# An adaLN layer with two attentions on eight cores: score matmuls over 128 partitions, zero matmuls in the attention, shift rows and a bias trip moved

### What does this kernel compute?

```python
q = (q_in @ Wq.T + bq).reshape(B, S, H, D)
k = (k_in @ Wk.T + bk).reshape(B, S, H, D)
v = (v_in @ Wv.T + bv).reshape(B, S, H, D)
scores = jnp.einsum('bqhd,bkhd->bhqk', q, k) * scale
scores = jnp.where(causal[None, None], scores, -inf)
attn = jax.nn.softmax(scores, axis=-1)
ctx = jnp.einsum('bhqk,bkhd->bqhd', attn, v).reshape(B, S, E)
attn_out = ctx @ out_proj_w.T + out_proj_b
x1 = _layer_norm(x + attn_out, ln1_w, ln1_b)
...                       # gates, the two best of 8 experts, a last layer norm
expert_outputs = jnp.einsum('bsd,efd->bsef', x1, expert_w) + expert_b
```

### Which lines change?

`q_st` and `k_st` grow from 74 to 128 partitions, so that each score matmul contracts over 128. The new rows of q are zeros and those of k ones, set by memsets at the start (VectorE 12 heads of q, GpSimd the rest), which take the place of the DMA that wrote the rows of ones. Eight matmuls of zeros (128x128 by 128x512, "z") stand in the early attention, and the one after the first score stays. The first shift rows are turned after the third filling of maxima instead of the fourth, the fillings, scores and sums are reordered, and two builds of rows come one filling later. The round trip of the expert biases through DRAM is split: its store is issued after the second shift rows, its load and the experts' weights after the fifth instead of the fourth.

```diff
@@ -34,6 +34,7 @@
 HALF = N // 2
 TH = T // 2
 EB_ROWS = 64
+PAD_HEADS = 12
 EB_COLS = NE * C // EB_ROWS
 PAIRED = (1, 2)
 ON_TENSOR = (2, 3)
...
@@ -73,22 +74,25 @@
 
 
 ENDS = [(0, 2), (2, 2), (4, 4), (8, 2), (10, 2), (12, 2), (14, 2)]
+EXPERTS_AFTER = 4
 
 FILLINGS = []
 for _pair in range(PAIRS):
     for _u in range(UNITS):
         FILLINGS.append((_pair, _u))
         if _u == 0:
-            FILLINGS += [("end", _e) for _e, (_h, _n) in enumerate(ENDS) if _h + _n == 2 * _pair]
+            FILLINGS += [("end", _e) for _e, (_h, _n) in enumerate(ENDS) if _h + _n == 2 * _pair and _e > 0]
+        if _u == UNITS - 1 and _pair == 0:
+            FILLINGS.append(("end", 0))
 FILLINGS.append(("end", len(ENDS) - 1))
 PLACE = {what: n for n, what in enumerate(FILLINGS)}
 
 
-BUILT_AFTER = {(0, 1): 1, (0, 2): 2, (1, 1): 3}
+BUILT_AFTER = {(0, 2): 1, (1, 0): 2, (1, 1): 3}
 VALUES_AFTER = (0, 1)
 
 
-PATTERN = "ffffffffsssffssffssfsfsffwfsfwwfssfssfssfssfssfswfssfssfwsffsfssswfswswscsswssswswswwwww"
+PATTERN = "ffffffffssfzsfzssfzfzssfzsfzssfzfzwfwfwfsssfsfwssfsfsfsssfwfsfsfsssffssswsfswswssscwssswwswswwww"
 
 
 def attention_order():
...
@@ -97,6 +101,7 @@
         "s": ((g, k) for g in range(G) for k in range(BANKS)),
         "w": ((g, kb) for g in range(G) for kb in SUMS),
         "c": iter([(0, 0)]),
+        "z": iter([(0, 0)] * PATTERN.count("z")),
     }
     return [(kind,) + next(kinds[kind]) for kind in PATTERN if kind in kinds]
 
...
@@ -186,7 +191,7 @@
         rstd = [sb(f"rstd{k}", [P, T]) for k in range(NORMS)]
 
 
-        q_st, k_st = sb("q_st", [ROWS, H, N], BF16), sb("k_st", [ROWS, H, N], BF16)
+        q_st, k_st = sb("q_st", [P, H, N], BF16), sb("k_st", [P, H, N], BF16)
 
         pick = sb("pick", [P, 4, G, P], BF16)
         q_rows, k_rows = sb("q_rows", [P, G, N], BF16), sb("k_rows", [P, G, N], BF16)
...
@@ -287,7 +293,6 @@
                 sp.dma_start(vectors_sb[:], vectors.rearrange("(o n) -> o n", o=1).to_broadcast([P, VECTORS_N])).then_inc(vectors_in, 16)
                 sp.dma_start(late_sb[:], late).then_inc(late_in, 16)
                 sp.dma_start(ebs[:], eb).then_inc(eb_in, 16)
-                sp.dma_start(k_st[TERMS:ROWS], ones).then_inc(ones_in, 16)
                 sp.dma_start(mask_bf[:], mask).then_inc(mask_in, 16)
                 sp.dma_start(pick[:], picks).then_inc(pick_in, 16)
 
...
@@ -321,6 +326,8 @@
                         sp.dma_start(k_st[row, heads].rearrange("c h n -> c (h n)"),
                                      kD[:, :, heads].rearrange("d r h n -> (d r) (h n)")).then_inc(stack_in[g], 16)
 
+                sp.wait_ge(q_pad, 2)
+                sp.wait_ge(k_pad, 2)
                 stacks(0)
                 for e, (h, heads) in enumerate(ENDS):
                     for s in range(SHIFTS):
...
@@ -333,13 +340,13 @@
                                      neg[e][0:heads * T, s]).then_inc(shift_in[e], 16)
                     if e < G - 1:
                         stacks(e + 1)
-                    if e == G - 1:
-                        sp.dma_start(experts_sb[:], experts).then_inc(experts_in, 16)
-
+                    if e == 1:
                         sp.wait_ge(eb_step, 2 * PARTS - 1)
                         sp.dma_start(ebD.rearrange("s (p c) -> p s c", c=EB_COLS), eb_parts[:]).then_inc(eb_stored, 16)
+                    if e == EXPERTS_AFTER:
                         sp.wait_ge(eb_stored, 16)
                         sp.dma_start(eb_rows[:], ebD).then_inc(eb_rows_in, 16)
+                        sp.dma_start(experts_sb[:], experts).then_inc(experts_in, 16)
 
                 for n, (lo, hi) in ((2, (0, 2)), (3, (2, 3)), (4, (3, 4))):
                     sp.wait_ge(res_ready, n)
...
@@ -364,6 +371,8 @@
                 pool.wait_ge(vaug_zero, 1)
                 for k in range(2):
                     nc.gpsimd.memset(v_columns(k)[..., D:D + 1], 1.0).then_inc(vaug_ones, 1)
+
+                nc.gpsimd.memset(k_st[:, 0:H // 2], 1.0).then_inc(k_pad, 1)
                 pool.wait_ge(half_set, 1)
                 for h in range(2):
                     inverse_root(0, halves(h)[0], h + 1)
...
@@ -376,6 +385,8 @@
                 pool.wait_ge(early_in, 16)
                 nc.gpsimd.tensor_tensor(wo_g[:], wos, col(LNG).to_broadcast([P, C]), ALU.mult).then_inc(wo_g_ready, 1)
                 nc.gpsimd.tensor_tensor(wqs, wqs, ident, ALU.add).then_inc(wq_plus, 1)
+                nc.gpsimd.memset(k_st[:, H // 2:H], 1.0).then_inc(k_pad, 1)
+                nc.gpsimd.memset(q_st[:, PAD_HEADS:H], 0.0).then_inc(q_pad, 1)
 
                 pool.wait_ge(lnb_ready, 1)
                 pool.wait_ge(gate_rows_ready, 1)
...
@@ -684,7 +695,6 @@
 
                 pe.wait_ge(ident_bf_ready, 1)
                 pe.wait_ge(mask_in, 16)
-                pe.wait_ge(ones_in, 16)
 
                 def fill_maxima(pair, u):
 
...
@@ -763,9 +773,9 @@
                             build_rows(BUILT_AFTER[(g, k)])
                         if (g, k) == VALUES_AFTER:
                             values()
-                    if kind == "s" and (g, k) == (0, 0):
-
-                        mm(pv_bank, still[:, 0:P], still[:])
+                    if kind == "z" or (kind, g, k) == ("s", 0, 0):
+
+                        keep_clock(1, pv_bank)
 
 
                 pe.wait_ge(exp_probs, G * BANKS)
...
@@ -839,6 +849,8 @@
             @blk.vector
             def _(dve):
                 nc.vector.memset(still[:], 0.0).then_inc(still_set, 1)
+
+                nc.vector.memset(q_st[:, 0:PAD_HEADS], 0.0).then_inc(q_pad, 1)
 
                 def stats_of(k, t, src):
 
```

More of the change, by code:

```diff
@@ L111, with build @@
 WARM_START, WARM_FIRST, WARM_SECOND, WARM_TURNED, WARM_CONTEXT, WARM_NORM = 10, 2, 13, 2, 7, 6
-def build(nc, x, first, keys, early, late, experts, eb, vectors, mask, ones, picks, out):
+def build(nc, x, first, keys, early, late, experts, eb, vectors, mask, picks, out):
     ctx = ExitStack()
@@ L209, in build @@
         w2g, b2g = sb("w2g", [P, C]), sb("b2g", [P, C])
-        x_in, first_in, keys_in, early_in, vectors_in, late_in, mask_in, ones_in, experts_in = sems(
-            "x_in first_in keys_in early_in vectors_in late_in mask_in ones_in experts_in")
+        x_in, first_in, keys_in, early_in, vectors_in, late_in, mask_in, experts_in = sems(
+            "x_in first_in keys_in early_in vectors_in late_in mask_in experts_in")
         half_set, warm_set, still_set, plus_set, ones_set, vaug_zero, vaug_ones, least_set = sems(
             "half_set warm_set still_set plus_set ones_set vaug_zero vaug_ones least_set")
+        q_pad, k_pad = sems("q_pad k_pad")
         ln_stats, ln_mean_var, ln_var_eps, ln_rstd = ([sems(f"{n}{k}")[0] for k in range(NORMS)] for n in (
@@ L1255, in layout @@
         "mask": np.where(r[None, :] > r[:, None], NEG, 0.0).astype(mybir.dt.np(BF16)),
-        "ones": np.ones((SHIFTS, H, N), mybir.dt.np(BF16)),
         "picks": pick.reshape(P, 4, G, P).astype(mybir.dt.np(BF16)),
@@ L1261, in layout @@
     return [{**o, **shared} for o in own]
-INPUTS = ("x", "first", "keys", "early", "late", "experts", "eb", "vectors", "mask", "ones", "picks")
+INPUTS = ("x", "first", "keys", "early", "late", "experts", "eb", "vectors", "mask", "picks")
 def kernel(**inputs):
```

### What did one profiled run look like?

How to read it: one execution, slowest core, us unless ns; L and a number is a source line. 1 busy time by engine, 2 the same in 40 slices (tenths; PEclk the granted TensorE clock), 3 DMA queues, 4 the chain that set the end, 5 groups by cost and what they waited for, 6 DMA issues and landing times.

```text
span 117.5 us, 1619 instructions; the slowest of 8 cores (109.1 to 117.5 us)
## 1 busy us (share of the span) xinstructions
PE 98.9 (84%) x544; PEld 46.5 (40%) x544; DVE 71.8 (61%) x195; ACT 40.2 (34%) x86; POOL 41.1 (35%) x94
## 2 busy tenths in 40 slices
PE   5769678858759879389999999999899999899950
PEld 2257556326327334132324434233223354542740
DVE  0480667999965488928435655553420676289992
ACT  5123030013723626333107645336286000138300
POOL 5092045445930003212013342305075009604642
PEclk9999999999995899855555555555899995999999
DMA  3999820000062505650071600000000000000003
GB/s 58 240 217 240 281 85 0 3 0 6 0 206 89 162 15 135 123 144 7 3 180 22 180 5 4 6 1 1 1 0 0 6 0 0 0 3 0 0 2 88
DMA packets 4394, 7.37 MB, mean 63 GB/s; under 512 B 1117, under 2 KB 3037, under 8 KB 4384
## 3 DMA queue, kind: packets, MB, share of 16 engines
q1 hardware_dynamic: 4242, 7.08, 23.3%
q10 hardware_dynamic: 144, 0.20, 0.9%
HBM read 6.18 MB, written 1.05 MB: 62 GB/s over the span
## 4 chain that ended last, share of the span: by engine, by line
PE 52%; DVE 22%; DMA 11%; issue 5%; ACT 3%; POOL 2%; SPq 2%; POOLq 1%; DVEq 0%
PE psum L542 50%; DMA vectors_sb<-in_vectors 8%; DMA q_st<-neg 3%; DVE zs L1172 3%; POOL rstd L360 2%; DVE mx L1045 2%; DVE hs L998 2%; DVE mix L1158 1%; DVE stats L845 1%; DVE parts L1027 1%; DVE rest L1021 1%; PE psum L718 1%; ACT probs L524 1%; DVE mv L850 1%; ACT parts L492 1%
## 5 line engine op out<-in xcount | busy, mean ns | idle before, releaser
L1045 DVE TENSOR_REDUCE mx<-psum 128x2 f32<-128x1024 f32 (+3 forms) x32 | 25.2, 822 | 16.7 <-PE psum L542 16.5
L524 ACT ACTIVATE probs<-psum 128x512 f32<-128x512 f32 x40 | 21.8, 598 | 24.0 <-PE psum L542 23.9
L432 POOL TENSOR_SCALAR_AFFINE_SELECT probs<-probs 128x256 f32<-128x256 f32 (+1 forms) x40 | 14.7, 367 | 42.2 <-ACT probs L524 41.4
L542 PE MATMUL psum<-q_st,k_st 74*128 74x384 bf16 (+2 forms) x64 | 18.8, 408 | 2.2 <-DMA q_st<-neg 1.7
L542 PE MATMUL psum<-still 128*128 128x512 bf16 x43 | 13.5, 460 | 1.3 <-DVE still L841 1.3
L542 PE MATMUL psum<-probs,vaug 128*18 128x512 f32 (+3 forms) x128 | 14.5, 565 | 0.0
L360 POOL TENSOR_TENSOR rstd<-ve,half 128x2 f32<-128x2 f32 (+1 forms) x12 | 8.0, 673 | 14.9 <-DVE ve L855 14.9
L542 PE MATMUL psum<-mask_bf,ident_bf 128*128 128x128 bf16 x64 | 10.1, 277 | 2.9 <-DVE mx L1045 1.9
L542 PE MATMUL psum<-k_rows,q_rows 32*128 32x512 bf16 (+3 forms) x64 | 11.1, 390 | 0.0
L542 PEld LDWEIGHTS psum<-q_st,k_st 74*128 74x128 bf16 x64 | 5.6, 115 | 14.0 <-issue 5.7
L542 PEld LDWEIGHTS psum<-mask_bf,ident_bf 128*128 128x128 bf16 x64 | 6.3, 125 | 10.4 <-issue 4.2
(11 more groups left out here) (159 smaller groups left out, 132.1 us busy)
## 6 DMA issues: line engine op xcount, KB each, us to landing
q_st<-qD SPq DMA_DIRECT2D x4, 288.0 KB
k_st<-kD SPq DMA_DIRECT2D x12, 96.0 KB
late_sb<-in_late SPq DMA_DIRECT2D x1, 896.0 KB, 12.2
vectors_sb<-in_vectors SPq DMA_DIRECT2D x1, 516.0 KB, 9.9
experts_sb<-in_experts SPq DMA_DIRECT2D x1, 516.0 KB, 3.6
early_sb<-in_early SPq DMA_DIRECT2D x1, 512.0 KB, 7.8
pick<-in_picks SPq DMA_DIRECT2D x1, 512.0 KB, 10.5
kD<-parts SPq DMA_DIRECT2D x3, 128.0 KB
```

The source lines that it names most:

```text
L432: nc.gpsimd.affine_select(diag, diag, pattern=pattern, compare_op=ALU.is_ge, fill=0.0, base=0, channel_multiplier=-1).then_inc(masked, 1)
L524: nc.scalar.activation(probs[g % 2][k][:], bank[n % 3], ACT.Exp, scale=SCALE).then_inc(exp_probs, 1)
L542: return nc.tensor.matmul(dst, lhsT, rhs, start=start, stop=stop, **flags)
L1045: last = nc.vector.tensor_reduce(mx[:, h:h + 2, qt], slot[:, :, lo:lo + (qt + 1) * P], AX_X, ALU.max)
```

### What were the times without the change?

| | |
|---|---|
| time, median of 3 runs | 120.53 us (119.55 to 122.05) |
| time of the profiled execution | 119.21 us |
| span of its slowest core | 117.5 us |
| TensorE busy | 98.9 us (84%) |
| VectorE busy | 71.8 us (61%) |
| ScalarE busy | 40.2 us (34%) |
| GpSimd busy | 41.1 us (35%) |
| chain that ended last | PE 52%, DVE 22%, DMA 11%, issue 5%, ACT 3% |

### Faster or slower?

New time over old: 0.8822, so faster.

| | before | after |
|---|---|---|
| time, median | 120.27 us (119.55 to 122.05, 4 runs) | 106.72 us (105.23 to 107.41, 4 runs) |
| ratio after to before | | 0.8822, 95% interval 0.8536 to 0.9107 |
| span of the slowest core | 117.5 us | 105.7 us |
| TensorE busy | 98.9 us | 89.0 us |
| VectorE busy | 71.8 us | 74.2 us |

The change makes the kernel 13.55 us faster. Ratios are taken over undisturbed runs alone, medians over all runs.

The account below looks back on a forecast made before the run. TensorE, paced by its clock, was taken to bound the slowest core in the attention. Full clock throughout would gain 13 us; about half to two thirds was taken: 120.5 - 7.5 = 113 us, range 107.5 to 120.

Parts of the forecast that it names:

- Main cause: Attention: TensorE bounds the slowest core and its clock sets the pace; 41 us at half speed on core 0.
- a microsecond at half speed: Attention, two cores of the kernel before: 22 us more at half speed cost 8.4 us, about 0.38 us each.
- the discount: Attention: some core still loses its clock for one shorter stretch, so half to two thirds of 13 us, 7.5 us.
- The wait for shift rows: Attention, core 0: stack loads and shift rows starting sooner should shrink TensorE's 1.70 us wait for the second shift rows.
- The zeros' price: Early attention: eight zero matmuls cost some 0.2 us each at full clock, 1.7 us in all, much in gaps.
- The memsets: Start: off the path; GpSimd's half of k takes 2 to 4 us, VectorE idles 3.49 us before x lands.
- The trip of the biases: DMA queue: moving the expert biases' trip frees the queue, but nothing waited on it; no gain given.
- VectorE as the next limit: Attention at full clock: VectorE, busy 4.17 us of 5 on core 1, becomes the limit and takes back part.
- The other side: Attention: clock falls as long, zeros at half speed add 3.4 us, memsets' slack used up: 124 us; chance slower 0.12.

### Why was the prediction right about the cause and too small in size?

**Main cause.** TensorE's clock in the attention is where the time came from. The wide scores or the zero matmuls, either of them beside the new order, ended its long losses: with the new order but neither of them the kernel took 117.88 us, with one of them 106.36 or 107.9 us, with both 106.72 us. On the slowest core the estimated time at 1.2 GHz went from 41 us (clock 0.825 over 117.5 us) to 7 us (0.967 over 105.7 us). The forecast had priced a microsecond at half speed at 0.38 us, from two cores of the kernel before (8.4 us of span for 22 us at half speed; unrounded it is 22.6 us and 0.37 us). The 34 us less then make 12.9 us. In the two profiled executions the span fell by 11.8 us, or 0.35 us for each, and the median time by 13.55 us. With the new order, but without wide scores and without zeros, two cores of one run again differed by 14.2 us (116.5 and 102.3 us) for 38 us at half speed, 0.37 us for each. So the price was about right.

**The step that failed** is the discount. The forecast had worked out a gain of 13 us for a clock kept through the attention, and then took half to two thirds of it, 7.5 us, because some core would lose its clock for a while. That made 113 us with a low end of 107.5 us; 106.72 us lies below it. By the forecast's own price, 7.5 us mean about 20 us less at half speed, which would leave some 21 us on the slowest core; 7 us were left. Some cores did lose the clock (the slowest after, at 0.50 between 45 and 50 us), but they had it back within 7 us. The forecast had no reason in the trace to price a short loss that high: in the kernel before, the losses that began near 50 us lasted 24 to 38 us on five cores, but only 3 to 10 us on the other three. The change left only short ones.

**What the parts are worth.** The forecast named zeros, wide scores and sooner shift rows together and priced the gain of none. Taken apart, median times of the slowest core in us (128 and zeros in the new order is the whole change, measured on another chip, beside 120.27 us for the kernel before). In brackets is the median span over all cores and runs:

| order | 74 partitions | 74 and zeros | 128 partitions | 128 and zeros |
|---|---|---|---|---|
| old | 119.48 (112.5) | not tried | 113.05 (107.7) | not tried |
| new | 117.88 (104.1) | 107.9 (102.4) | 106.36 (102.8) | 106.72 (103.0) |

In the new order the wide scores and the zeros stand in for each other: either takes off 10 to 11.5 us, the second adds nothing that shows. The new order by itself gives the slowest core nothing that can be told from noise (117.61 to 118.29 us in three runs and 111.57 us in one, against 115.53 to 124.37 us before), but beside the wide scores it is worth 6.7 us, the moved trip counted in. The gains do not add, since all act on the same thing.

**What the slowest core hides.** Over all cores, the new order alone took the median span from 112.5 to 104.1 us, most of the 9.7 us that order and wide scores bring together. The wide scores in the old order took it to 107.7 us. So the order does most for the typical core, and the wide scores or the zeros stop the long loss (37.6 us on the slowest core with the order alone) that one or two cores still had and that sets the time of the chip.

**Why the order counts.** In the old order with wide scores TensorE waited 3.4 to 4.7 us between 38 and 56 us, by core, for shift rows and for VectorE's maxima; in the new order with wide scores and without zeros 1.0 to 3.0 us. With more waiting goes more time at half speed even with wide scores: 7 to 20 us on seven of eight cores, against 2 to 10 us on all. That the waits are what costs the clock is argued from this and not shown by itself: in the new order with wide scores cores waited 2.20 and 2.26 us for the first shift rows and kept full clock.

**The wait for shift rows.** The forecast had it shrink from the 1.70 us of the slowest core before. On six of eight cores it fell to at most 0.5 us in the early attention, on two it grew to 2.6 and 2.8 us, now for the first shift rows, and the slowest core after is one of the two.

**The zeros' price.** The eight zero matmuls were put at 1.7 us, much of it in gaps. With them the kernel took 106.72 us, without them 106.36 us, and the ranges overlap: no price shows. The gaps took them at least in part, as TensorE's waits for the maxima in the early attention are 0.8 to 1.0 us by core without the zeros and at most 0.3 us with them.

**The memsets** that fill the new rows are off the path, as forecast, but with little to spare: VectorE's 3072 words took 2.62 us and ended 0.26 us before x landed, GpSimd's half of k took 3.51 us (forecast 2 to 4 us) and ended 0.18 us before it was wanted. The Trainium skill, "VectorE: DVE Perf Modes", section "Zero memsets can be issued as uint32 (trn2)", says that a memset takes a cycle an element whatever the type, and that one of zeros on VectorE over 2-byte elements can be issued at 4 bytes an element. The trace agrees for VectorE: 6144 bf16 zeros stand there as 3072 uint32.

**The trip of the biases.** The forecast said that nothing waited on the round trip of the expert biases through DRAM. That was read from the slowest core, and it is wrong of others: in the kernel before, TensorE waited 1.9 to 2.1 us on three of eight cores for shift rows that stood in SyncE's queue behind the store, and the clock of each fell inside that wait or less than 1 us behind it. With wide scores in the old order all cores had such a wait (2.43 us on one, behind a queue that stood from 60.66 to 64.66 us). In the new order the trip costs nothing that shows: without zeros and with the trip back in its old place the kernel took 106.14 us, with the trip moved 106.36 us.

**VectorE as the next limit.** It was to take part of the gain back. It is busier (4.14 of 5 us between 50 and 55 us on the slowest core), but TensorE's waits for the maxima fell instead of growing, from 1.6 to 2.4 us by core in the early attention to at most 0.3 us, and to at most 1.0 us without the zeros, which fill part of that time.

**The other side.** The forecast's way to a slower kernel, 124 us, was a clock that stays down as long as before with the zeros at half speed inside a full TensorE. It did not come about, since the zeros kept the clock up where they were: with 74 partitions and zeros no core was below full clock between 54 and 86 us.

### What carries over to other kernels?

Price a clock loss from the cores of one run: two cores that do the same work at different mean clocks give microseconds for each microsecond at half speed, and here that price (0.37 us) came near what the full recovery gave (0.35 us). Then ask of a change how long a loss will last, and not only whether gaps are left, and do not discount a worked-out gain without a row that says so. When several edits aim at the same clock, test them apart: here wide scores or zeros sufficed beside the new order, and the moved trip was worth nothing there that could be measured. And read all cores, not only the slowest: it hid that the new order had helped most of them, and that on three cores TensorE did wait behind the trip.

### What was unexpected of the hardware?

- A busy TensorE is no guard for its clock. With scores at 74 partitions and no zeros, a core busy 4.07 of 5 us, with no wait over 0.52 us, fell to 0.50 near 51 us and stayed there for over 30 us at 4.8 to 5.0 us busy of 5. With scores over 128 partitions a core as busy (4.01 us) kept 1.00. The Trainium skill, "TensorE: Matmul & The Clock Gate", section "What's actually happening", says that activity releases the throttle and ties the clock to how busy the engine has been; the trace differs where the work is narrow (74-row scores, 32-row maxima, 18-column sums): there full busy time did not release it, and the measurement decides.
- Padding the contraction costs no matmul time and acts on the clock. At full clock four score matmuls of 384 columns took 0.61 us over 74 rows and over 128. Padding 74 rows to 128 with zeros against ones took the kernel from 117.88 to 106.36 us in the new order, and from 119.48 to 113.05 us in the old, there with the memsets in place of a DMA. What of the padding acts is not shown: other widths, and other values in the added rows, were not run.
- The clock can fall at the very start of a wait. With wide scores and the old order a core that waited 2.8 us fell to 0.50 when 0.3 us of the wait had passed, and was back at full clock after about 10 us. The Trainium skill, "TensorE: Matmul & The Clock Gate", section "HAM oscillation — how this bites in real kernels", describes waits for DMA that cost the clock. The trace agrees in part: the fall lies in such a wait, but two cores of other kernels waited 2.20 and 2.26 us for shift rows, with wide scores in the new order, and kept full clock.
